# Scatters, row loads and some additions moved to the third and fourth ticks, with a third buffer of routed rows

## What was changed

Scatters of block `r - 1` move from the fifth and sixth tick to the seventh and eighth, behind the rows of block `r + 1`, each group of four waiting for the tick's first maxima. So that the rows may lie longer, `XR` and `IDX` get a third buffer, with three semaphores. The loads of `xin` move from a first to a third tick, and those of `XQ` wait for their own tick. Additions of slots in fourth ticks are issued in the third tick of the next unit.

```diff
-        IDX = sb("IDX", [P, 2, 2, QT], U32)
+        IDX = sb("IDX", [P, 3, 2, QT], U32)
...
-            XR = sb("XR", [P, 2, 2, QT, ROW], F32, routing)
+            XR = sb("XR", [P, 3, 2, QT, ROW], F32, routing)
...
-                    if r >= 2:
-                        scattered(r - 2)
-                    dve.do.tensor_copy(IDX[:, r % 2, k], gm[:, 6 + k]).then_inc(sem["dve_to"])
+                    if r >= 3:
+                        scattered(r - 3)
+                    dve.do.tensor_copy(IDX[:, r % 3, k], gm[:, 6 + k]).then_inc(sem["dve_to"])
...
-                if r >= 2:
-                    pool.wait_ge(sem[f"sc_{r % 2}"], 128 * (r // 2))
-                    pool.wait_ge(sem["pe_xT"], r - 1)
+                if r >= 3:
+                    pool.wait_ge(sem[f"sc_{r % 3}"], 128 * (r // 3))
+                    pool.wait_ge(sem["pe_xT"], r - 2)
...
-                        slots, bass.IndirectOffsetOnAxis(ap=IDX[:, r % 2, k, t:t + 1], axis=0), XR[:, r % 2, k, t, :],
-                        None).then_inc(sem[f"sc_{r % 2}"], 16)
+                        slots, bass.IndirectOffsetOnAxis(ap=IDX[:, r % 3, k, t:t + 1], axis=0), XR[:, r % 3, k, t, :],
+                        None).then_inc(sem[f"sc_{r % 3}"], 16)
 
             def route(G):
                 r, h = divmod(G, 8)
-                if r == NB and h == 4:
-                    scatter(r - 1, slice(0, 8), [0] * 8)
-                if 0 < r < NB and h in (4, 5):
-                    scatter(r - 1, slice(4 * h - 16, 4 * h - 12), [2 * G + 1, 2 * G + 1, 2 * G + 2, 2 * G + 2])
+                if r == NB and h == 6:
+                    scatter(r - 1, slice(0, 8), [2 * G + 1] * 8)
                 if r >= NB:
                     return
                 if h in (2, 3):
@@ -1090,6 +1088,8 @@
                     if h == 6:
                         power(r + 1)
                         routed_rows(r + 1)
+                if r and h in (6, 7):
+                    scatter(r - 1, slice(4 * h - 24, 4 * h - 20), [2 * G + 1] * 4)
 
...
-            def add_rows(i):
+            def add_rows(i, start):
                 pool.wait_ge(sem["dve_ys"], i + 1)
                 added_before(("sadd", i))
+                if start:
+                    pool.wait_ge(sem["dve_max"], start)
...
             def experts(G):
+                if G % 4 == 2 and G > 2:
+                    for i, what, *c in PLAN[G - 3]:
+                        if what == "back":
+                            add_rows(i, 2 * G + 1)
                 for i, what, *c in PLAN[G]:
                     if what == "turn":
                         notes(i)
-                    if what == "back":
-                        add_rows(i)
+                    if what == "back" and G % 4 != 3:
+                        add_rows(i, 0)
 
...
-                if g == 12 and b:
+                if g == 14 and b:
+                    sp.wait_ge(sem["dve_max"], 2 * G + 1)
                     load_x(b + 2)
...
-                sp.wait_ge(sem[f"sc_{LAST % 2}"], 128 * (LAST // 2 + 1))
-                sp.wait_ge(sem[f"sc_{(LAST - 1) % 2}"], 128 * ((LAST - 1) // 2 + 1))
+                for r in (LAST, LAST - 1, LAST - 2):
+                    sp.wait_ge(sem[f"sc_{r % 3}"], 128 * (r // 3 + 1))
...
                 if r < NB and h == 6:
+                    sp.wait_ge(sem["dve_max"], 2 * G + 1)
                     load_q(r + 2)
             for k in range(2):
```

More of the change, by code:

```diff
@@ L36 @@
     x_0 x_1 x_2 xq_0 xq_1 b_tab spare_out pads base rrow_0 rrow_1 RB_0 RB_1 st_0 st_1 st_2 again
-    rows_0 rows_1 e1_0 e1_1 e2_0 e2_1 bt_0 bt_1 bt_2 sadd sc_0 sc_1
+    rows_0 rows_1 e1_0 e1_1 e2_0 e2_1 bt_0 bt_1 bt_2 sadd sc_0 sc_1 sc_2
     pe_warm pe_hT pe_V pe_k pe_q pe_S pe_PV pe_OP pe_oT pe_xT pe_r1 pe_lg pe_lgT pe_pos pe_cnt pe_xg pe_h1
@@ L244, in turn_x @@
                 came_free(bk)
-                turn(bk, lambda t: XR[:, r % 2, 0, t, 0:D]).then_inc(sem["pe_xT"])
+                turn(bk, lambda t: XR[:, r % 3, 0, t, 0:D]).then_inc(sem["pe_xT"])
                 free[bk] = sem["act_xTs"], r + 1
@@ L690, in scattered @@
             def scattered(r):
-                dve.wait_ge(sem[f"sc_{r % 2}"], 128 * (r // 2 + 1))
+                dve.wait_ge(sem[f"sc_{r % 3}"], 128 * (r // 3 + 1))
             def positions(r):
@@ L709, in place @@
                     dve.wait_ge(sem["dve_row"], 2 * r + k + 1)
-                    if r >= 2:
-                        scattered(r - 2)
-                    dve.do.tensor_copy(IDX[:, r % 2, k], gm[:, 6 + k]).then_inc(sem["dve_to"])
+                    if r >= 3:
+                        scattered(r - 3)
+                    dve.do.tensor_copy(IDX[:, r % 3, k], gm[:, 6 + k]).then_inc(sem["dve_to"])
                     dve.wait_ge(sem["act_tanh"], r + 1)
                     dve.wait_ge(sem["pool_spare"], 1)
-                    dve.do.tensor_scalar(XR[:, r % 2, k, :, D + 1], gm[:, 5], 0.5 - k, 0.5, ALU.mult,
+                    dve.do.tensor_scalar(XR[:, r % 3, k, :, D + 1], gm[:, 5], 0.5 - k, 0.5, ALU.mult,
                                          ALU.add).then_inc(sem["dve_wt"])
@@ L1016, in routed_rows @@
                 rx = sqo[:, r, 0:QT].unsqueeze(2).to_broadcast(full)
-                a, c = (XR[:, r % 2, k, :, 0:D] for k in range(2))
+                a, c = (XR[:, r % 3, k, :, 0:D] for k in range(2))
                 pool.wait_ge(sem["dve_mv"], QT * r + QT)
                 pool.wait_ge(*side("xq", r))
-                if r >= 2:
-                    pool.wait_ge(sem[f"sc_{r % 2}"], 128 * (r // 2))
-                    pool.wait_ge(sem["pe_xT"], r - 1)
+                if r >= 3:
+                    pool.wait_ge(sem[f"sc_{r % 3}"], 128 * (r // 3))
+                    pool.wait_ge(sem["pe_xT"], r - 2)
                 pool.do.tensor_tensor(c, XQ[:, r % 2], mean, ALU.subtract).then_inc(sem["pool_xc"])
@@ L1030, in routed_rows @@
                 for k in range(2):
-                    pool.do.iota(XR[:, r % 2, k, :, D:D + 1].bitcast(I32), [[P, QT], [0, 1]], base=r * S,
+                    pool.do.iota(XR[:, r % 3, k, :, D:D + 1].bitcast(I32), [[P, QT], [0, 1]], base=r * S,
                                  channel_multiplier=1).then_inc(sem["pool_tok"])
@@ L1297, in _ @@
                 sp.wait_ge(sem[f"rrow_{k}"], 64 * (UNITS // 2))
-                sp.wait_ge(sem[f"sc_{k}"], 128 * (NB // 2))
+            scattered()
             for k in range(3):
```

## The computation

```
xn  = layernorm(x)
h   = rmsnorm(xn) * norm_scale
q, k, v = h @ wq, h @ wk, h @ wv                  # 16 heads of 64
att = softmax(q k^T / 8) v  per head;  att = att @ w_out + b_out
logits = silu(xn @ rw1 + rb1) @ rw2 + rb2         # 8 experts
p, e   = softmax over the two largest logits
ffn    = sum over the two e:  p * (silu(xn @ w1[e] + b1[e]) @ w2[e] + b2[e])
out = x + att + ffn
```

## Where the time went without the edit

| | before |
|---|---|
| median of 3 runs | 2148.2 us (2147.32 to 2149.41) |
| profiled execution: time, span | 2150.07 us, 2148.3 us |
| mean granted TensorE clock | 0.966 |
| TensorE busy | 2036.8 us, 95% |
| VectorE, ScalarE, GpSimd busy | 1599.2, 1231.3, 696.2 us |
| weighted values, L316, TensorE | 632.2 us |
| scatters, L1074, GpSimd | 128 of 973 ns, 124.5 us |
| additions, L1104, GpSimd | 156 of 1563 ns, 243.9 us |

### Profiler output for the unedited kernel

How to read it: one execution, slowest core, us unless ns; L and a number is a source line. 1 busy time by engine, 2 the same in 40 slices (tenths; PEclk the granted TensorE clock), 3 DMA queues, 4 the chain that set the end, 5 groups by cost and what they waited for, 6 DMA issues and landing times.

```text
span 2148.3 us, 72213 instructions
## 1 busy us (share of the span) xinstructions
PE 2036.8 (95%) x31498; PEld 1116.7 (52%) x31498; DVE 1599.2 (74%) x2219; ACT 1231.3 (57%) x3000; POOL 696.2 (32%) x615
## 2 busy tenths in 40 slices
PE   8999999999999999999999999999999999999997
PEld 5545454554545455544555555555555555554544
DVE  6977777887777887777887777767686868686865
ACT  5654454654455554554466666666566666666663
POOL 3333443423343332343102322323223223332142
PEclk9999999999999999999999999999999999999999
DMA  3112111101111110111232423233323323232332
GB/s 90 42 44 86 39 35 42 34 20 41 42 32 42 42 29 25 42 27 37 68 82 37 81 48 71 47 76 55 68 58 60 67 51 72 51 67 52 61 54 48
DMA packets 146557, 110.92 MB, mean 52 GB/s; under 512 B 26785, under 2 KB 133153, under 8 KB 146209
## 3 DMA queue, kind: packets, MB, share of 16 engines
q1 hardware_dynamic: 115648, 85.58, 15.6%
q0 software_dynamic: 30592, 20.73, 7.3%
HBM read 78.27 MB, written 30.07 MB: 50 GB/s over the span
## 4 chain that ended last, share of the span: by engine, by line
PE 63%; ACT 13%; DVE 13%; issue 10%; DMA 1%; SPq 0%; POOL 0%; POOLq 0%; DVEq 0%
PE pair L316 19%; PE pair L297 15%; ACT PR L882 11%; PE pair L451 6%; DVE NM L545 6%; PE pair L442 6%; PE pair L329 3%; PE pair L282 3%; PE pair L226 3%; PE pair L270 3%; PE pair L258 3%; DVE OT L562 2%; DVE PT L553 2%; PE pair L370 2%; ACT KS L858 1%
## 5 line engine op out<-in xcount | busy, mean ns | idle before, releaser
L882 ACT ACTIVATE PR<-pair,NM 128x512 f32<-128x512 f32 x1024 | 691.3, 686 | 763.3 <-DVE NM L545 701.6
L545 DVE TENSOR_REDUCE NM<-pair 128x2 f32<-128x1024 f32 x512 | 605.0, 1215 | 109.1 <-PE pair L297 93.5
L316 PE MATMUL pair<-PT,V 32*64 32x256 f32 x16384 | 632.2, 397 | 41.7 <-issue 28.8
L553 DVE STREAM_TRANSPOSE PT<-PR 128x1024 f32<-128x1024 f32 x512 | 628.9, 1238 | 55.2 <-ACT PR L882 36.0
L316 PEld LDWEIGHTS pair<-PT,V 32*64 32x64 f32 x16384 | 429.0, 137 | 290.9 <-issue 229.7
L297 PE MATMUL pair<-KS,QS 64*32 64x512 f32 x8192 | 509.4, 598 | 10.6 <-ACT KS L858 6.2
L1104 POOL DMA_INDIRECT out<-YS,IDW x156 | 243.9, 1563 | 698.9 <-DVE YS L801 655.3
L297 PEld LDWEIGHTS pair<-KS,QS 64*32 64x32 f32 x8192 | 130.5, 106 | 249.1 <-issue 190.5
L794 DVE SCALAR_TENSOR_TENSOR HH<-ZT,ZZ 128x512 f32<-128x512 f32 x156 | 104.1, 688 | 205.9 <-ACT ZT L955 179.9
L1063 POOL TENSOR_TENSOR TH<-TH,HS 128x512 f32<-128x512 f32 x64 | 81.7, 1277 | 425.2 <-ACT HS L922 425.2
L882 ACT ACTIVATION_READ_ACCUMULATOR PR<-pair,NM 128x1 f32 x1024 | 206.8, 202 | 0.0
(11 more groups left out here) (116 smaller groups left out, 1564.6 us busy)
## 6 DMA issues: line engine op xcount, KB each, us to landing
RB<-l_rows SPq DMA_DIRECT2D x128, 256.0 KB
E<-in_w SPq DMA_DIRECT2D x78, 256.0 KB
XG<-slots SPq DMA_DIRECT2D x39, 264.0 KB
xin<-in_x SPq DMA_DIRECT2D x16, 256.0 KB
XQ<-in_x SPq DMA_DIRECT2D x16, 256.0 KB
l_rows<-RT SPq DMA_DIRECT2D x256, 2.0 KB
slots<-PAD SPq DMA_DIRECT2D x15, 264.0 KB
out<-YS,IDW POOLq DMA_INDIRECT x156
```

Of the source, the lines that this page charges most:

```text
L316: m = pe.do.matmul(bank[GH + a][DH * c:DH * c + DH, 0:256], V4[rows, g % 2, k, DH * c:DH * c + DH], moving, start=(k == 0), stop=(k == 15) ...
L545: dve.do.tensor_reduce(NM[:, step % 4], pairs[s % 2][:], AX.X, ALU.max, negate=True).then_inc(sem["dve_max"])
L553: dve.do.transpose(PT[:].rearrange("p c k q -> p (c k) q")[:, :, 32 * slot:32 * slot + 32], PR[:, step % PRB].rearrange("p r k -> p (r k)" ...
L882: act.do.activation(PR[:, step % PRB, r, :], bank[2 * (s % 2) + r], ACT.Exp, bias=NM[:, step % 4, r:r + 1], accum_out=RS[:, g % 2, r, at:a ...
```

## Expected

TensorE was taken to bound the kernel. Of a 158 us stake 75 were taken as gained, plus 5 or less for the moved additions; the forecast was 2080 us, 2005 to 2140, with no sum to it written out.

## Timing with the edit

Run time went down by 1.7%.

The changed kernel took 2112.5 us (median of 8 runs, 2107.4 to 2115.4) against 2148.8 for the kernel before in the same runs: 0.983 of its time, 95% interval 0.982 to 0.984, 36 us or 1.7% less. The profiled execution spans 2106.5 us against 2148.3, so the two profiles show 41.8 us between them, a little more than the medians.

A forecast was written before the change was run, and what follows sets the result against it.

The forecast's parts named there:

- what bounds the kernel and where: TensorE bounds the kernel; in the first half it loses 10.5 us once in eight ticks, while the eight scatters run.
- a stake of 158 us: All 15 scattered blocks of the first half lose 10.5 us each in TensorE, 158 us together.
- the other candidate: First half: the loads of rows, also moved, cause TensorE's loss; then nearly all 158 us are gained.
- where the scatters would land: Behind the next block's rows, ready at 509.75; ending near 519.8, across the 64 value matmuls and into the next tick.
- the term for what is left: Loss remaining per routed block after the move, set by how long TensorE lives on what it has ahead.
- the middle one: TensorE reaches the next tick's weighted values before starving; loss per block near 5 us, 75 us gained in all.
- the first case: TensorE starves at the value matmuls; about 9 us less 2 of work lost, little more than 30 gained in all.
- the later half: Moved additions of fourth-tick slots, in the second half where TensorE is busy nearly throughout: 5 us or less gained.
- the risk that the forecast named for every block: Value matmuls and next tick's weighted values both starve, and late reciprocals add to it: 12 us per block, 2170 us.

## Looking back

### Why the forecast was right in direction and about twice too large

The forecast was 2080 us (2005 to 2140), 68 less than before; measured were 2112.5, 36 less or 1.7%. It gave a chance of 0.86 to a faster kernel and of 0.05 to one that stays the same; a change of less than 2% counts as the same here, so the outcome is the one that got 0.05.

**The main cause.** The change moves a loss more than it removes one. While the eight indirect scatters of GpSimd run, about 10 us per routed block, TensorE gets only a few instructions each 0.73 us, in the old place as in the new, from about 3 us behind the start of the first scatter to about 1.5 us behind the end of the last. Without any scatters eight ticks take 53.2 us; before the change they took 63.7, with the sixth tick at 16.0 us in place of 5.6, and after it 61.5, with the eighth tick at 11.0 in place of 6.6 and the next first tick at 9.6 in place of 5.5. So 8.3 of 10.4 us per block remain, and 15 blocks give back 32 us. With the scatters alone put back the kernel took 2132.5 us against 2112.5, and the sixth tick was 15.95 us again. What makes the new place 2.1 us per block cheaper no run separates.

**Right: what bounds the kernel and where.** The forecast read the loss of 10.5 us in each of 15 blocks as TensorE waiting behind the scatters, and a stake of 158 us. The kernel without scatters took 1972.3 us, 175 less than the kernel before in the same runs, and its blocks 798.2 us against 954.9: the stake is confirmed at 157 us. The loads of rows, the other candidate, were worth nothing measurable: with them alone put back the kernel took 2108.5 us, its ratio of 0.982 within the interval of the change.

One reading inside it was off. The forecast had TensorE "at full pace" again behind the scatters, at 496.15; but there 77 weighted matmuls take 4.21 us, 55 ns each, where 128 of them elsewhere take 3.71, 29 ns each. The stretch in the kernel before (busy us of PE, PEld, DVE, ACT, POOL, then the granted clock, DMA share, GB/s):

```profile
496.00:500.00 4.00, 3.85 (x77) 3.02 (x77) 0.00 (x0) 0.00 (x0) 0.00 (x0) 0.52 0.02 4
```

So about 2 of the 10.5 us (4.21 less 77 x 29 ns, an estimate) are the granted clock at its lower level, which follows the wait, and not the wait itself.

**Right: where the scatters would land.** They were forecast behind the next block's rows, some 3 us into the eighth tick. In 14 of the 15 blocks they start 3.1 to 3.9 us into it, and they run across the value matmuls into the next tick.

**Wrong: the term for what is left.** The forecast named three cases by how long TensorE lives on what it has ahead: it starves at the value matmuls (L258), with about 9 us less 2 of work lost per block and little more than 30 us gained; it reaches the next tick's weighted values, with near 5 lost and 75 gained; or the loads were the culprit. It took the middle one. The runs show 8.3 us lost and 32.3 us gained, the first case. In the block traced around 490 us 53 of the 64 value matmuls go out, and then TensorE is down to a few instructions each 0.73 us, about 3 us behind the start of the first scatter. That it would lose less by getting further does not hold either: in the first scattered block all 64 value matmuls passed, TensorE fell to the same pace at the next tick's scores, 3.6 us behind the first scatter, and that tick took 13.48 us in place of 5.52: 8.0 us lost, at a granted clock of 1.00. The trace of before already spoke for this. There, too, TensorE was down to four weight loads at a time within 2.7 us of the first scatter's start at 484.79:

```profile
487.49 0.21 PEld L316 LDWEIGHTS pair<-PT,V 32*64 32x64 f32 x4 [0.53 <-issue]
```

The sums around this term are loose as well. The end of the scatters, 519.8, plus 1.5 less 511.2 is 10.1, not about 9; less 2 of work it is 8.1, close to the 8.3 measured. A loss of 5 in place of 10.5 would give 82 us over 15 blocks, not 75. And 75 with 5 for the additions would make 2068 us, not 2080; the forecast does not say where the other 12 went.

**Wrong: the later half.** The forecast gave the moved additions 5 us or less because TensorE is busy nearly throughout there. With the additions alone put back the kernel took 2127.2 us, about 15 more, and the ticks from 144 on 1002.5 us against 986.2. The additions are indirect DMAs of GpSimd as well, and stretch 128 weighted matmuls from 3.7 to 5.7 us, which a busy share counts as work. In the third tick they lie under eight expert matmuls of 3.67 us together, where few instructions are needed, and cost nothing that shows.

**Not seen: the handover.** The last block's scatters now start two ticks later. SyncE works in the order of its program; it waits for them to land before it writes the padding rows, and writes these before it sends the reciprocals. Its wait for the scatters is 19.7 us, 3.9 before, and once the row of reciprocals comes late. This is the risk that the forecast named for every block; it came once. The wait and the timeline there (SPq is SyncE's DMA queue):

```profile
SPq L58 <- DMA slots<-XR,IDX: 19.7, 1, 19.7
...
1049.04 3.86 SPq L1212 DMA_DIRECT2D slots<-PAD  x4
...
1060.64 1.86 SPq L1166 DMA_DIRECT2D l_rows<-RT  x4
...
1065.19 1.28 SPq L1171 DMA_DIRECT2D RB<-l_rows  x2
...
1071.29 3.78 PE L282 MATMUL pair<-HF,WQ 128*128 128x256 f32 x8 [7.08 <-DVE OT L562]
```

The tick of these reciprocals began at 1050.4, and they left 10.2 us later; in the kernel before they left at 1085.03 in a tick that began at 1084.4. TensorE stood 7.08 us, and the sixteen ticks of the handover took 128.9 us against 121.1.

The sum of the profiles: 32.3 + 17.2 - 7.8 = 41.7 of 41.8 us. With these measured terms in place of its own the forecast would have come to 2148 - 32 - 17 + 8 = 2107; the profiled run took 2108.3.

### What to carry to other kernels

Before work that disturbs an engine is moved, price the new place by the same measure as the old: here by how many TensorE instructions are due while the indirect DMAs of GpSimd run, not by how busy TensorE is. Small matmuls (128 in 3.7 us) lost 10.4 us under scatters that take about 10, and 2.0 us under four additions; eight long ones (3.67 us) lost nothing under four additions, and no run put long ones under scatters. A tick in the trace that has the same work without the suspect gives the stake; and a busy share hides stretched work, as in the later half.

### What the runs showed of the hardware

A scatter's cost to TensorE did not fall with its bytes: 16-byte rows took 0.96 us of GpSimd each like those of 528 bytes, and cost 8.7 us per block against 8.3 (one run). The bursts come 0.7 to 0.8 us apart with either, at times twice that, in weighted values (487.49 and 488.22 before the change), values, transposes and scores alike.

Plain writes of the same bytes through SyncE's queue cost 0.2 us per block, though in a lighter tick. They were not fewer packets: against the changed kernel the profile page's hardware_dynamic queue, SyncE's, moved 134080 in place of 115648, and the software_dynamic one, GpSimd's, 26496 in place of 30592. The Trainium skill ("Advanced Engine Details and Errata", DGE: Hardware vs Software) says that GpSimd's processors make the descriptors of its DMAs while SyncE's come from dedicated hardware; the two runs agree with a cost that hangs on that path, but neither shows the descriptors themselves. Whether it is the indirect addressing or the issue by GpSimd stays open: no run has a plain write from GpSimd.

What exactly keeps the instructions from TensorE stays open too. Late delivery of instructions would fit bursts that don't care what the instructions are, and no run here watched it. The profile page's instruction queue moved 4.05 MB in 247 packets, 16.4 KB each, in every one of these kernels. The Trainium skill ("Runtime: NRT & Kernel Launch", Instruction fetch mechanics) says that engines refill in blocks of 16 KiB, which agrees, and that the cost of this is mostly hidden, which no run here tested under scatters.
